# Sigmoid attention with a two-deep software pipeline: batches of four key tiles in place of three and two, and a ring of eight attention-weight tiles in place of six

**Trace summary.** One profiled execution on the slowest core, in us unless ns is written; L12 is line 12 of the kernel. 1 busy time (PEld: TensorE's weight loads), 2 busy tenths in 40 slices (PEclk: granted clock), 3 DMA queues, 4 the chain that ended last, 5 costly groups with the idle time before them and its releaser, 6 DMA issues.

```text
span 2214.4 us, 38369 instructions; the slowest of 8 cores (2184.3 to 2214.4 us)
## 1 busy us (share of the span) xinstructions
PE 2167.2 (98%) x13940; PEld 1141.3 (52%) x13940; DVE 1305.6 (59%) x1537; ACT 958.8 (43%) x1508; POOL 36.9 (2%) x19
## 2 busy tenths in 40 slices
PE   6999999999999999999999999999999999999999
PEld 3444557687777777777874333333333333333444
DVE  5420452635354444444436999988888888888322
ACT  3421112434343443434435665565666566665111
POOL 2300000000000000000000000000000000000000
PEclk9889999999999999999999999999999999999999
DMA  8141330101010101000041020201010102000332
GB/s 244 66 148 53 98 84 6 38 17 35 6 44 6 35 8 42 16 25 15 16 134 29 20 77 20 58 1 58 1 58 1 58 1 77 1 1 1 95 95 95
DMA packets 72694, 104.25 MB, mean 47 GB/s; under 512 B 3776, under 2 KB 54080, under 8 KB 70464
## 3 DMA queue, kind: packets, MB, share of 16 engines
q1 hardware_dynamic: 72512, 101.80, 15.3%
HBM read 68.24 MB, written 33.55 MB: 46 GB/s over the span
## 4 chain that ended last, share of the span: by engine, by line
PE 86%; DVE 9%; issue 3%; ACT 1%; DMA 0%; DVEq 0%; SPq 0%; ACTq 0%
PE accp L645 16%; DVE slotA L1083 5%; PE sc L468 5%; PE sc L470 5%; PE sc L469 5%; PE sc L630 4%; PE sc L502 4%; PE sc L503 4%; PE sc L504 4%; PE sc L634 4%; PE sc L632 4%; PE sc L702 3%; PE sc L704 2%; PE sc L706 2%; PE sc L572 2%
## 5 line engine op out<-in xcount | busy, mean ns | idle before, releaser
L1299 ACT ACTIVATE slotC<-sc 128x1024 f32<-128x1024 f32 x342 | 336.1, 1024 | 215.3 <-PE sc L635 188.7
L1083 DVE TENSOR_TENSOR slotA<-slotA,slotC 128x1024 f32<-128x1024 f32 x300 | 367.3, 1224 | 32.5 <-ACT slotC L1299 3.4
L645 PE MATMUL accp<-slotC 128*64 128x512 f32 x684 | 327.9, 602 | 0.0
L647 PE MATMUL accp<-slotC 128*64 128x512 f32 x684 | 327.9, 602 | 0.0
L914 DVE TENSOR_TENSOR slotB<-slotB 128x512 f16<-128x512 f32 x168 | 115.7, 689 | 237.0 <-ACT slotB L1231 236.5
L1299 ACT ACTIVATE wblk<-sc 128x1024 f32<-128x1024 f32 x170 | 168.5, 1025 | 107.3 <-PE sc L635 93.6
L630 PE MATMUL sc<-slotC 64*128 64x512 f16 x512 | 195.1, 381 | 1.9 <-ACT co L1283 1.0
L631 PE MATMUL sc<-slotC 64*128 64x512 f16 x512 | 195.2, 381 | 0.0
L468 PE MATMUL sc<-slotA,slotB 128*128 128x512 f16 x512 | 194.9, 381 | 0.0
L469 PE MATMUL sc<-slotA,slotB 128*128 128x512 f16 x512 | 194.8, 380 | 0.0
L470 PE MATMUL sc<-slotA,slotB 128*128 128x512 f16 x512 | 194.8, 380 | 0.0
(11 more groups left out here) (213 smaller groups left out, 4530.0 us busy)
## 6 DMA issues: line engine op xcount, KB each, us to landing
qk_d<-slotB SPq DMA_DIRECT2D x64, 256.0 KB, 3.2
slotC<-qk_d SPq DMA_DIRECT2D x16, 1024.0 KB, 8.3
slotB<-x SPq DMA_DIRECT2D x16, 512.0 KB, 7.9
v_d<-slotB SPq DMA_DIRECT2D x32, 256.0 KB, 2.4
slotC<-v_d SPq DMA_DIRECT2D x8, 1024.0 KB, 13.5
slotA<-x SPq DMA_DIRECT2D x16, 512.0 KB, 5.1
out<-slotA SPq DMA_DIRECT2D x16, 512.0 KB, 3.7
slotB<-w SPq DMA_DIRECT2D x9, 512.0 KB, 7.1
```

The lines of the kernel that those rows point to most:

```text
L645: pe.matmul(acc_b[0:64, :], v[:, kt * 128: kt * 128 + 64], w[:, 0:512], start=(kt == 0), stop=(kt == NKT - 1))
L647: pe.matmul(acc_b[64:128, :], v[:, kt * 128 + 64: kt * 128 + 128], w[:, 512:1024], start=(kt == 0), stop=(kt == NKT - 1)).then_inc(av_done, 1)
L1083: dve.tensor_tensor(acc, acc, sig[i % 6], ALU.add).then_inc(asum_done, 1)
L1299: act.activation(sig[i % 6], ps[i % 3][:, :], AF.Sigmoid, scale=0.125).then_inc(sig_done, 1)
```

**Starting point.**

- time, median of 3 (lowest to highest): 2288.48 us (2195.09 to 2484.51)
- profiled execution: time / span of its slowest core: 2216.01 / 2214.4 us
- TensorE busy: 2167.2 us, 98% of the span
- VectorE busy: 1305.6 us, 59%
- ScalarE busy: 958.8 us, 43%
- 1520 to 2040 us (attention): TensorE / VectorE / ScalarE busy: 100% / 88% / 61%
- granted TensorE clock in that stretch: 1.00
- one score step / one value step, start to start, in a batch: 0.65 / 0.86 us
- one sigmoid of 128x1024: 1.02 us
- one addition of 128x1024 on VectorE: 1.22 us

**Computes.**

```python
xn = _layernorm(x, axis=-1)
x = x + _L0_attn_ref(xn, Wq, Wk, Wv, Wo) + _L0_ffn_ref(xn, ...)

def _L0_attn_ref(x, Wq, Wk, Wv, Wo):          # 16 heads of 64
    q, k, v = (proj(Wq), proj(Wk), proj(Wv))
    scores = jnp.einsum('bhqd,bhkd->bhqk', q, k) * SCALE
    w = jax.nn.sigmoid(scores)
    w = w / (w.sum(axis=-1, keepdims=True) + EPS)
    out = jnp.einsum('bhqk,bhkd->bhqd', w, v)
    out = out.transpose(0, 2, 1, 3).reshape(B, S, H)
    return jnp.einsum('bsh,oh->bso', out, Wo)
```

**Patch.** A group's 16 steps go in four batches of four, where they went in batches of three, three, three, three, two and two. The ring has eight places: two tiles, which are the output buffers of the last stage, join the six. ScalarE's copy of the finished accumulator comes after the fourth sigmoid of a group, where it came after the third, and the denominators are still issued after the second batch. The three PSUM buffers of the scores stay as they are.

```diff
-BATCHES = [3, 3, 3, 3, 2, 2]
+BATCHES = [4] * 4
...
-        sig = [C[:, 12288 + r * 1024: 13312 + r * 1024] for r in range(4)] + [w[:, :] for w in wblk]
+        sig = [C[:, 12288 + r * 1024: 13312 + r * 1024] for r in range(4)]
+        sig += [w[:, :] for w in wblk] + outt
...
             def value_step(i):
...
-                v, w = v_sb[pair % 2], sig[i % 6]
+                v, w = v_sb[pair % 2], sig[i % 8]
...
-                        dve.scalar_tensor_tensor(acc, sig[(i - 1) % 6], ATT_EPS / 128.0, sig[i % 6],
+                        dve.scalar_tensor_tensor(acc, sig[(i - 1) % 8], ATT_EPS / 128.0, sig[i % 8],
                                                  ALU.add, ALU.add).then_inc(asum_done, 1)
...
-                        dve.tensor_tensor(acc, acc, sig[i % 6], ALU.add).then_inc(asum_done, 1)
+                        dve.tensor_tensor(acc, acc, sig[i % 8], ALU.add).then_inc(asum_done, 1)
...
                 act.wait_ge(sc_done, i + 1)
-                if i >= 6:
-                    act.wait_ge(av_done, i - 5)
-                    act.wait_ge(asum_done, sums_upto(i - 6))
-                act.activation(sig[i % 6], ps[i % 3][:, :], AF.Sigmoid, scale=0.125).then_inc(sig_done, 1)
+                if i >= 8:
+                    act.wait_ge(av_done, i - 7)
+                    act.wait_ge(asum_done, sums_upto(i - 8))
+                act.activation(sig[i % 8], ps[i % 3][:, :], AF.Sigmoid, scale=0.125).then_inc(sig_done, 1)
```

**After the run.** New time over old: 1.0079, so slower.

The changed kernel takes 2215.0 us (median of 6; six of the kernel before: 2242.2 us). The ratio is 1.0079, with a 95% interval of 1.0041 to 1.0116: the change made the kernel slower by 0.8%, by the ratio about 17 us.

The account below looks back on a forecast made before the run. The prediction took TensorE to set the pace in the last 24 of 32 groups. 12 us over these groups plus 3 to 4 us at the end made +15 us: 2216 us, between 2193 and 2240.

Parts of the forecast that it names:

- The switch: TensorE, between scores and values: two switches fewer per group, each about 0.26 us there and back, worth 0.5 us per group.
- The pause: TensorE, fourth score of each batch: waits for the first score's sigmoid, about 0.25 us lost per batch, 1.0 us per group.
- The groups it reaches: Attention's 32 groups: only the last 24 follow TensorE, VectorE being the limit before; 12 us more over those 24.
- The later denominators: At the end, before the last denominators: VectorE's sums trail TensorE by some 4 us more, costing 3 to 4 us.
- The sum and its base: Whole kernel: +15 us in all, on undisturbed times before of 2195 to 2216 us, giving 2216 us.
- The rival: VectorE's whole chain: denominators 4 us later in each group stall it, about 2300 us; slower by over 2%: chance 0.08.

**Why the prediction was right about the wait and wrong about its reach.**

**The main cause.** Batches of four are slower because there are three score buffers in PSUM: the fourth score of each batch has to wait until ScalarE has taken the sigmoid of the first. With that sigmoid cut to half of its columns, and all else of the change kept, a group of 16 key tiles took 25.98 us in place of 27.03 us, and the kernel 2187.7 us in place of 2214.4 us; the kernel before has 26.50 us and 2195.5 us. The lengths are those of the groups from the tenth on: there the change saves 0.52 us a group (two switches between scores and values) and pays 1.05 us (four pauses). In all 128 batches of one core the fourth score started 0.14 us after that sigmoid's end.

The Trainium skill says in "Perfetto Trace Analysis", section Optimization Strategy, that "the same gap repeating" on the engine that should be saturated can mean that there isn't enough SBUF or PSUM for the next tile. This trace agrees: the gap is 0.25 us in every batch, and it goes when the buffer comes free sooner.

**The switch, right.** The prediction took a switch from scores to values and back as 0.26 us, from a batch's 4.77 us less its steps (by its own figures it is 0.24 us: three times 0.65 and three times 0.86 us are 4.53 us). Measured, with the pauses taken away: 26.50 less 25.98 us a group, 0.26 us each for two. In "TensorEngine Tiling (Array Packing)", section Key Properties, the Trainium skill says that a change of tiling mode drains TensorE; here the scores use halves of the rows (64x128) and the values halves of the columns (128x64), and the 0.26 us are in line with that, though no run here changed the mode alone.

**The pause, right.** It was worked out as 1.03 us to the start of the first sigmoid, 1.02 us for it and 0.15 us to TensorE, 2.20 us against the 1.95 us of three scores: 0.25 us. The fourth score did start 2.20 us after the first (1787.00 to 1789.20), 0.25 us late. With a single batch of four in a group (3, 3, 3, 3, 4), one pause paid and one switch saved left the group at 26.50 us, the length before.

**The groups it reaches, wrong.** The prediction said that only the last 24 of 32 groups can follow TensorE, because in the first eight VectorE goes into the reciprocal without a wait and is therefore the limit. So it put their loss at nothing. That step failed. VectorE did take about 26.94 us for each of those groups, but TensorE ran at its own 26.5 us nearly all the way. The kernel before on core 5, from the second denominators and reciprocal to the third:

```profile
1224.58 0.59 PE L657 MATMUL denp<-slotA,onesk 128*64 128x512 f32 x1
...
1226.18 3.35 DVE L1059 RECIPROCAL co<-denp 128x512 f32<-128x512 f32 x1
...
1251.08 0.59 PE L657 MATMUL denp<-slotA,onesk 128*64 128x512 f32 x1
...
1253.12 3.35 DVE L1059 RECIPROCAL co<-denp 128x512 f32<-128x512 f32 x1
```

26.50 us on TensorE against 26.94 us on VectorE. VectorE falls back by 0.44 us a group, and the ring takes that up: the next three denominators follow after 26.49 or 26.50 us each, and only the three behind them, after 26.65, 26.94 and 27.29 us, cost TensorE anything, 1.4 us in all. In the two groups behind that, without the extra work, VectorE caught up, with reciprocals 25.0 and 25.9 us after the one before. With the ring of eight and the old batches, even those 1.4 us were gone: TensorE's denominators came every 26.49 us, VectorE's reciprocals every 26.94 us.

After the change TensorE needs 27.03 us in those groups, more than VectorE's 26.94 us, and loses there as elsewhere: from the first denominators to the tenth 243.6 us in place of 239.9 us, 3.7 us that the prediction had at nothing. A reciprocal without a wait was no proof of a limit: in the changed kernel the profile shows none before most reciprocals of these groups either, and TensorE's 27.03 us set the pace. VectorE's 26.94 us only kept a faster TensorE from gaining there, as the kernel with the halved sigmoid showed, which took 26.94 us a group there and 25.98 us later.

**The later denominators, right in kind, too large in size.** Foreseen were 3 to 4 us at the end, because the denominators come one longer batch later and VectorE's sums trail TensorE by more. The way from the last-but-one reciprocal to the output projection is VectorE's and stays at 23.5 us, so the delay does show at the end, as a wait of TensorE for the last sum. On core 5 it grew from 3.02 to 5.16 us, by 2.1 us. Before the change and after it:

```profile
2017.04 1.09 PE L657 MATMUL denp<-slotA,onesk 128*64 128x512 f32 x1 [3.02 <-DVE slotA L1083]
...
2034.29 1.09 PE L658 MATMUL denp<-slotA,onesk 128*64 128x512 f32 x1 [5.16 <-DVE slotA L1084]
```

That is the work by which the denominators moved back, two score steps and one value step: 2 times 0.65 and 0.86 us are 2.2 us. With the batches 3, 3, 3, 3, 4, which leave the denominators at their old place, the wait was 3.01 us.

**The sum and its base.** Foreseen were 12 us over 24 groups and 3 to 4 us at the end, 15 us in all. On core 5 TensorE's way from the first score to the last denominators, without that last wait, grew from 850.8 to 867.6 us (853.8 less 3.0 us before, 872.8 less 5.2 us after): by 16.8 us over all 32 groups. With the wait's 2.1 us that makes 19.0 us in the attention. The timed ratio makes it 17 us (9 to 25). So the groups were put too low and the end too high, and in the sum the two errors partly met. A third error is the base, which was too high: 2216 us less 15 us is a base of 2201 us, between the lowest time and the 2216 us of the profiled execution, and the kernel before takes 2195.5 us. That the predicted 2216 us lie so close to the measured 2214.4 us is therefore partly luck. The number also lay below the first measured median of 2288 us, and so read as a gain beside that median; the forecast was a loss against the base, and a loss it was.

**The rival, ruled out.** That the later denominators would hold up VectorE's whole chain, for some 100 us, didn't happen: before its reciprocal VectorE waits 1.93 us a group, 0.53 us more than before, just as much as the group grew. With six places in the ring and the same batches of four, something of the kind does happen: ScalarE waits 3.99 us a group for a place that VectorE has yet to add, a group takes 29.08 us, and the kernel 2273.4 us, 3.6% more than before. The two added places take no part of the pause away, but they keep the loss at 0.8%.

**What to carry to other kernels.**

Before a batch is made longer, count its steps against the buffers that they fill: in this kernel a batch longer than the number of buffers waits inside itself for the engine that empties them, and the price is the first buffer's whole way (here 1.03 us to the sigmoid's start, 1.02 us for it and 0.15 us to TensorE) less the steps that hide it (three of 0.65 us). Set that against the switch saved, 0.26 us here for each batch left out. One batch of four in place of two of two broke even; four batches of four pay four pauses and save two switches. A neighbour engine that shows no waits needn't be the limit as long as a ring takes up its lag: compare the periods of both engines over the same groups first, before the change and as they would be after it.

**What the runs showed of the hardware.**

A pause of 0.25 us between the starts of matmuls shows as a much smaller gap in the busy time, since the matmuls before it are still in the pipeline: the profile gives a matmul of the scores 0.38 us, while the next one for the same half starts 0.22 us after it. In 470 us, with 17.4 groups of four pauses (17 us by starts), TensorE's busy time fell by only 6.7 us, or 0.10 us a pause. The Trainium skill calls matmul busy time a bad metric for how close a kernel is to roofline, because matmuls are pipelined ("Trainium Kernel Development and Optimization", section Performance Expectations), and this trace agrees.

The way from the end of a sigmoid to the matmul that waits for it was 0.15 us, as read at the start of the stage of the kernel before, and 0.14 us in every one of the 128 batches of the changed kernel (core 5), so a handover seen once, in the first group, was good enough to price them all.
